# The constant row of an MLP's output: kept four times over and written by one matmul of 512 columns

## The chip, the cores and the metric

One Trainium2 chip; the program runs on one of its cores. A core has five engines that run side by side, each through its own instructions in order: TensorE (PE: matmuls; the profile lists its weight loads apart, as PEld), VectorE (DVE), ScalarE (ACT), GpSimd (POOL) and SyncE (SP, which here issues transfers). They wait for each other through semaphores. SBUF is the memory on the core that all of them read; PSUM is the one that TensorE writes, in banks of 512 float32 columns by 128 partitions. The metric is the time of the whole program on the device in microseconds (us); lower is better.

## The reference

`x` is 32 batches of 128 rows of 128 numbers. Two gated parts are added to it, the second working on what the first made:

```python
x = x + tanh(g_xattn[0]) * xattn(layernorm(x), ctx_1024, ctx_1024, mask, W1, b1, W2, b2)
x = x + tanh(g_ffn[0])   * ffn(layernorm(x), w1, b1, w2, b2)

# xattn(q, k, v): both q and k go through the same two linear maps
qk   = einsum(qp, kp) / sqrt(128) + mask        # 128 x 120 per batch
out  = einsum(softmax(qk), v)

# ffn: 128 -> 512 -> 128, in fixed point
xq   = clip(round(x * 16), -128, 127) / 16      # weights and biases: * 64, / 64
h    = relu(fixed_quant(xq @ w1q.T + b1q))      # again * 16 and 8 bits
out  = h @ w2q.T + b2q
```

Both normalisations have no learned scale. The part that is changed makes the row that is the same for every one of the 128 x 32 output rows of `ffn`: the bias `b2q`, less a correction that comes from the way in which the kernel holds its 8-bit numbers.

## The kernel before, in words

The 32 batches ("tiles", 128 rows by 128 columns each) are worked on in nine groups of 2, 4, 4, 4, 4, 4, 4, 4 and 2 (`TILES`). Group g goes through these stages: statistics of x (DVE, `stats1`), their roots (POOL, `roots`), normalising (POOL or DVE), transposing (PE, `transpose_x`), copying out of PSUM (ACT), scores (PE), adding the mask and taking the row extremes (DVE, `row_maxima`), exponentials (ACT), transposing the probabilities (PE, `transpose_probs`, L452), scaling and copying them (ACT, L563), the product with v (PE, `attend`, L459), adding it to x (DVE, `residual`, L675), second statistics (DVE) and roots (POOL), quantising (POOL, L365), transposing (PE, `transpose_xq`, L474), copying (ACT, L570), the hidden layer (PE, `hidden`, four matmuls into four banks, L485), its relu (ACT L581 or DVE L702, one instruction per bank), the output layer (PE, `mlp_out`) and the result (DVE, `result`, L711), which SP stores.

The order of the stages on each engine is written out by hand: `DUE` gives each stage of each group a number, and `schedule` sorts an engine's stages by it. Each engine so works on several groups at once, and what ties the engines together are the semaphores: rings of 3 to 5 buffers in SBUF, and single banks in PSUM that the next group reuses. `bank_A` takes the transposed probabilities of a group and then its product with v, so `transpose_probs` of group g waits until `residual` of group g-1 has read the bank (`x2_done`). `bank_O` takes the output layer, so `mlp_out` of group g waits until `result` of group g-1 has read it (`y_dve`).

The 8-bit activations are held as the low byte of a 16-bit number whose high byte is constant, so each number read as bf16 is 128 too large. The product of that excess with the weights does not depend on the row. `fold_base` (L402) computes it once on PE, with the bias, into 64 partitions of `bank_O`. `copy_base` (ACT, L531) rounds it to 16 bits into `base_h`, and `split_base` (DVE, L652) replaces the copy on partitions 32 to 63 by what the rounding lost, so that the two halves together hold the row precisely. `units_h` is the matrix of 64 x 128 with 256 everywhere. In `mlp_out` a product of `units_h` and `base_h` writes the row into all 128 partitions of `bank_O` ahead of the sum over the four chunks of h: one matmul per tile (L495), then 4 x TILES[g] matmuls of 128 columns (L500).

`copy_base` and `split_base` run once, at 21.3 us and 21.6 us of the span; the matmuls of L495 stand in each of the nine groups, from 24.7 us to 57.5 us.

Of the kernel before, what the change touches and what calls it, by code (L numbers as in the profile page):

```python
# [7 lines left out]
ALU = mybir.AluOpType  # L8
# [3 lines left out]
F16 = mybir.dt.float16  # L12
# [15 lines left out]
TILES = [2, 4, 4, 4, 4, 4, 4, 4, 2]  # L28
# [76 lines left out]
def block_of(name):  # L105
    return name[0], int(name[1:] or 0)


def flamingo_gated_block(nc, feed, rows, out, D, K, HID):
# [4 lines left out]
    TG = max(TILES)  # L114
# [9 lines left out]
    with ExitStack() as es:  # L124
        def sb(name, shape, dt=F32):
            return es.enter_context(nc.sbuf_tensor(name, shape, dt))

        def pb(name, shape, dt=F32):
            return es.enter_context(nc.psum_tensor(name, shape, dt))

        def sem(name):
            return es.enter_context(nc.semaphore(name))
# [11 lines left out]
        for n, names in enumerate(LOADS):  # L144
            for name in names.split():
                kind, g = block_of(name)
# [22 lines left out]
        fb1_q = sb("fb1_q", [P, C])  # L169
        fb2_8 = sb("fb2_8", [1, D], I8)  # L170
        fb2_q = sb("fb2_q", [1, D], BF16)
        base_h = sb("base_h", [2 * 32, D], F16)
        less_base = sb("less_base", [P, 2 * 32], BF16)
        sixteen_h = sb("sixteen_h", [1, 2 * 32], BF16)
        units_h = sb("units_h", [2 * 32, P], F16)
# [45 lines left out]
        bank_O = pb("bank_O", [P, N])  # L221
# [11 lines left out]
        def wait_block(engine, name):  # L233
# [5 lines left out]
        gate_mm, fold_mm, fold_cp, quant8, bias8, quantd, w1_up, corr_mm, corr_cp, base_cp = (  # L239
            sem(n) for n in ("gate_mm", "fold_mm", "fold_cp", "quant8", "bias8", "quantd", "w1_up", "corr_mm",  # L240
                                                            "corr_cp", "base_cp"))
# [14 lines left out]
        def wait_chunk(engine, c, g):  # L256

            if RELU_ACT[c][g]:
                engine.wait_ge(h_act[c], RELU_ACT[c].before(g + 1))
            else:  # L260
                engine.wait_ge(h_dve[c], RELU_DVE[c].before(g + 1))
# [22 lines left out]
        def tile(j):  # L284
            return slice(j * D, (j + 1) * D)
# [6 lines left out]
        def cols(g, n=D):  # L292
            return slice(0, TILES[g] * n)
# [86 lines left out]
        def _(pe):  # L380
# [107 lines left out]
            def mlp_out(g):  # L488
                if g == 0:
                    pe.wait_ge(consts, 4)  # L490
                    pe.wait_ge(base_cp, 1)
                else:
                    pe.wait_ge(y_dve, g)
                for j in range(TILES[g]):
                    nc.tensor.matmul(bank_O[:, tile(j)], units_h[:, :], base_h[:, :], start=(j == 0), stop=False)  # L495
                for c in range(C):
                    wait_chunk(pe, c, g)
                    for j in range(TILES[g]):
                        at = slice(c * N + j * D, c * N + (j + 1) * D)
                        mm = nc.tensor.matmul(bank_O[:, tile(j)], h16[g % MLP_RING][:, at].bitcast(BF16),  # L500
                                              w2_q[:, c * D:(c + 1) * D], start=False,
                                              stop=(j == TILES[g] - 1 and c == C - 1))
                mm.then_inc(o_ready, 1)
# [3 lines left out]
                     transpose_x=transpose_x, project_keys=project_keys, scores=scores,  # L507
                     transpose_probs=transpose_probs, attend=attend, transpose_xq=transpose_xq,
                     hidden=hidden, mlp_out=mlp_out)

        @block.scalar
        def _(act):
# [15 lines left out]

            def copy_base():
                act.wait_ge(corr_mm, 1)  # L530
                nc.scalar.copy(base_h[:, :], bank_O[0:64, 0:D]).then_inc(corr_cp, 1)  # L531

            def copy_keys(g):
                if g == 0:
# [37 lines left out]
            def relu(c):  # L572
                def stage(g):
# [5 lines left out]
                    if g >= MLP_RING:  # L579
# [4 lines left out]

            schedule(once=dict(round_bias=round_bias, gate=gate,
                               copy_base=copy_base),
                     copy_xT=copy_xT, copy_keys=copy_keys, exponentials=exponentials, copy_probsT=copy_probsT,
                     copy_xqT=copy_xqT, **{f"relu{c}": (relu(c), RELU_ACT[c]) for c in range(C)})

        @block.vector  # L590
        def _(dve):
# [57 lines left out]

            def split_base():  # L650
                dve.wait_ge(corr_cp, 1)
                nc.vector.tensor_tensor(base_h[32:64, :], bank_O[32:64, 0:D], base_h[32:64, :],  # L652
                                        ALU.subtract).then_inc(base_cp, 1)

            def row_maxima(g):
                i = g % RING
# [49 lines left out]
            def result(g):  # L706
                if g == 0:
# [6 lines left out]
            schedule(once=dict(fold_cp1=fold_cp1, fold_cp2=fold_cp2, negate_mask=negate_mask,  # L714
                               round_weights=round_weights, widen_w1=widen_w1,
                               split_base=split_base),
                     stats1=stats1, normalise_dve=(normalise_dve, XN_DVE), row_maxima=row_maxima,
                     reciprocals=reciprocals, residual=residual, stats2=stats2, quantise_dve=(quantise_dve, XQ_DVE),
# [47 lines left out]
```

## Time and profile before

| what | us |
|---|---|
| median of three runs (63.62, 63.79, 63.90) | 63.79 |
| the profiled execution, its own time | 63.01 |
| its span, from the first to the last instruction | 61.1 |
| PE busy / DVE busy | 55.8 / 51.1 |
| ACT busy / POOL busy | 47.6 / 45.3 |
| all 32 matmuls of L495, by their busy time | 3.3 |
| `copy_base` / `split_base`, one instruction each | 0.25 / 0.28 |

The span is the stretch in which instructions run; the rest of an execution's own time (1.9 us here) lies around it. An engine's busy time is the union of its instructions. A matmul's listed duration holds the way through the array, during which the next ones already run, so that neighbouring matmuls overlap: what one of them takes from its engine is the distance from its start to the next one's start. On DVE and ACT neighbouring instructions overlap too, by less. The granted clock of TensorE is full in the whole span.

### The profile page before, as it was taken

How to read it: one execution, taken by the hardware profiler on the slowest of the kernel's cores; microseconds unless marked ns; L12 is line 12 of the kernel's file. 1: busy time of each engine (PE TensorE's matmuls, PEld its weight loads, DVE VectorE, ACT ScalarE, POOL GpSimd, SP SyncE). 2: the span in 40 equal slices, each digit the busy share in tenths (PEclk: the TensorE clock that was granted, in tenths of full speed). 3: DMA queues.
4: the chain of work that ended last, by engine and by line, in shares of the span. 5: the costliest groups of instructions: out<-in, count | busy, mean ns of one | idle time of the engine just before them, and what ended most of it. 6: DMA issues, size and time to landing. Idle time of an engine off the chain costs nothing.

```text
span 61.1 us, 1713 instructions
## 1 busy us (share of the span) xinstructions
PE 55.8 (91%) x516; PEld 45.5 (74%) x521; DVE 51.1 (83%) x216; ACT 47.6 (78%) x132; POOL 45.3 (74%) x92
## 2 busy tenths in 40 slices
PE   3999999999998999999999999999999999959720
PEld 3999965998776879868894998798798487818310
DVE  4669796999888989899999999999799968991730
ACT  0810088995997899999999999999999898785700
POOL 4999999999999997989899999479049693070000
PEclk9999999999999999999999999999999999999999
DMA  0899999999999500020004000040040031404042
GB/s 0 207 321 374 340 368 392 401 382 387 394 367 374 201 12 5 16 86 0 0 0 172 0 0 0 16 172 0 0 172 0 0 134 48 172 0 172 0 172 86
DMA packets 5483, 9.08 MB, mean 148 GB/s; under 512 B 610, under 2 KB 2659, under 8 KB 5475
## 3 DMA queue, kind: packets, MB, share of 16 engines
q1 hardware_dynamic: 5328, 8.85, 40.5%
q10 hardware_dynamic: 146, 0.13, 0.7%
q8 instruction: 4, 0.07, 0.4%
q14 instruction: 5, 0.03, 0.1%
HBM read 6.88 MB, written 2.10 MB: 147 GB/s over the span
## 4 chain that ended last, share of the span: by engine, by line
POOL 48%; issue 16%; PE 14%; DVE 12%; DMA 4%; POOLq 1%
POOL rs L347 21%; POOL xq L365 16%; POOL xn L355 11%; DMA feed_sb<-in_feed 4%; DVE st L601 4%; DVE y_sb L711 3%; PE bank_O L500 3%; DVE feed_sb L675 2%; PE bank_A L452 2%; DVE ve L604 2%; PE bank_A L459 1%; PE bank_S L443 1%; PE bank_T L434 1%; PE bank_T L419 1%; PE bank_H L474 1%
## 5 line engine op out<-in xcount | busy, mean ns | idle before, releaser
L347 POOL TENSOR_TENSOR rs<-ve,half 128x4 f32<-128x4 f32 (+2 forms) x17 | 16.7, 986 | 7.3 <-DVE nm L606 7.2
L581 ACT ACTIVATE h<-bank_H,fb_q 128x512 int8<-128x512 f32 (+1 forms) x26 | 15.3, 648 | 2.3 <-PE bank_H L485 1.9
L365 POOL TENSOR_SCALAR xq<-feed_sb,nm,rs 128x128 int8<-128x128 f32 x30 | 13.5, 464 | 0.8
L601 DVE BATCH_NORM_STATS2 st<-feed_sb 128x6 f32<-128x256 f32 x32 | 12.3, 420 | 0.9 <-DMA feed_sb<-in_feed 0.8
L554 ACT ACTIVATE pr<-sc,mn 128x120 f32<-128x120 f32 x32 | 12.3, 393 | 0.3 <-DVE mn L663 0.2
L355 POOL TENSOR_SCALAR xn<-feed_sb,nm,rs 128x128 f32<-128x128 f32 x25 | 11.2, 459 | 0.5
L443 PEld LDWEIGHTS bank_S<-kpT,xaT 128*128 128x128 f32 x64 | 8.2, 191 | 2.2 <-issue 2.0
L675 DVE SCALAR_TENSOR_TENSOR feed_sb<-bank_A,rec,feed_sb 128x128 f32<-128x128 f32 x32 | 9.1, 343 | 0.6 <-issue 0.4
L711 DVE SCALAR_TENSOR_TENSOR y_sb<-bank_O,tg_out,feed_sb 128x512 f32<-128x512 f32 (+1 forms) x9 | 6.2, 691 | 3.5 <-PE bank_O L500 3.1
L459 PE MATMUL bank_A<-feed_sb,prT 120*128 120x128 f32 x64 | 8.9, 278 | 0.0
L500 PE MATMUL bank_O<-w_q,h 128*128 128x128 bf16 x128 | 8.8, 220 | 0.0
L459 PEld LDWEIGHTS bank_A<-feed_sb,prT 120*128 120x128 f32 x64 | 7.9, 191 | 1.0 <-ACT prT L563 0.7
L443 PE MATMUL bank_S<-kpT,xaT 128*128 128x120 f32 x64 | 8.7, 276 | 0.0
L546 ACT ACTIVATE xaT<-bank_T 128x512 f32<-128x512 f32 (+1 forms) x9 | 4.9, 548 | 4.4 <-PE bank_T L434 4.3
L500 PEld LDWEIGHTS bank_O<-w_q,h 128*128 128x128 bf16 x128 | 7.2, 98 | 1.1
L663 DVE CUSTOM_DVE_ANT_0 sc<-bank_S,mask_neg 128x120 f32<-128x120 f32 x32 | 7.1, 275 | 0.7 <-PE bank_S L443 0.7
L485 PE MATMUL bank_H<-xqT,w_q 128*128 128x512 bf16 (+1 forms) x31 | 7.3, 352 | 0.3
L702 DVE TENSOR_SCALAR h<-bank_H,fb_q 128x512 int8<-128x512 f32 (+1 forms) x10 | 6.7, 667 | 0.1
L383 PE MATMUL bank_H<-zeros_h 128*128 128x128 bf16 x70 | 5.7, 254 | 1.0 <-POOL zeros_h L325 1.0
L563 ACT ACTIVATE prT<-bank_A,tg 120x512 f32<-120x512 f32 (+1 forms) x9 | 5.8, 648 | 1.0 <-PE bank_A L452 0.6
L554 ACT ACTIVATION_READ_ACCUMULATOR pr<-sc,mn 128x1 f32 x32 | 6.3, 198 | 0.0
L383 PEld LDWEIGHTS bank_H<-zeros_h 128*128 128x128 bf16 x70 | 5.4, 118 | 1.0 <-POOL zeros_h L325 1.0
(72 smaller groups left out, 83.3 us busy)
## 6 DMA issues: line engine op xcount, KB each, us to landing
feed_sb<-in_feed SPq DMA_DIRECT2D x14, 256.0 KB, 6.1
out_y<-y_sb SPq DMA_DIRECT2D x7, 256.0 KB, 2.0
feed_sb<-in_feed SPq DMA_DIRECT2D x7, 240.0 KB, 5.9
feed_sb<-in_feed SPq DMA_DIRECT2D x1, 514.0 KB, 5.7
feed_sb<-in_feed SPq DMA_DIRECT2D x4, 128.0 KB, 5.8
out_y<-y_sb SPq DMA_DIRECT2D x2, 128.0 KB, 1.8
feed_sb<-in_feed SPq DMA_DIRECT2D x1, 180.0 KB, 3.9
feed_sb<-in_feed ACTq DMA_DIRECT2D x1, 129.0 KB, 2.9
```

What stands on the lines that cost most here:

```text
L347: nc.gpsimd.tensor_tensor(rs[:, cols], ve[:, cols], half[:, 0:cols.stop - cols.start], ALU.pow).then_inc(rs_done, 1)
L355: nc.gpsimd.tensor_scalar(xn[g % RING][:, tile(j)], x_of(g, j), nm1[:, of(g, j, 1)], rs[:, root_cols(1, g, j)], ALU.add, ALU.mult).then_in ...
L365: nc.gpsimd.tensor_scalar(low_byte(xq16[g % MLP_RING], tile(j)), x_of(g, j), nm2[:, of(g, j, 1)], rs[:, root_cols(2, g, j)], ALU.add, ALU. ...
L383: nc.tensor.matmul(bank_H[3][:, 0:P], zeros_h[:, :], zeros_h[:, :], start=True, stop=True)
L443: mm = nc.tensor.matmul(bank_S[:, j * K:(j + 1) * K], xaT[g % RING][:, tile(j)], kpT[g % KEY_RING][:, j * K:(j + 1) * K], start=True, stop ...
L459: mm = nc.tensor.matmul(bank_A[:, tile(j)], prT[g % RING][:, tile(j)], v_of(g, j), start=True, stop=True)
L500: mm = nc.tensor.matmul(bank_O[:, tile(j)], h16[g % MLP_RING][:, at].bitcast(BF16), w2_q[:, c * D:(c + 1) * D], start=False, stop=(j == TI ...
L554: nc.scalar.activation(pr[i][:, j, :], sc[i][:, j, :], ACT.Exp, scale=-1.0, bias=mn[:, of(g, j, 1)], accum_out=den[:, of(g, j, 1)]).then_i ...
L581: nc.scalar.activation(low_byte(h16[g % MLP_RING], hcols(c, g)), bank_H[c][:, cols(g)], ACT.Relu, bias=fb1_q[:, c:c + 1]).then_inc(h_act[c ...
L601: nc.vector.bn_stats(both, pair).then_inc(st_done, 1)
L675: nc.vector.scalar_tensor_tensor(out=x_of(g, j), in0=bank_A[:, tile(j)], scalar=rec[:, of(g, j, 1)], in1=x_of(g, j), op0=ALU.mult, op1=ALU ...
L711: nc.vector.scalar_tensor_tensor(out=y_sb[:, of(g)], in0=bank_O[:, cols(g)], scalar=tg_out[:, 0:1], in1=fed(f"x{g}"), op0=ALU.mult, op1=AL ...
```

## The change

`base_h` has room for the row once per tile of a group (64 x 4 x 128 in place of 64 x 128). The two instructions that fill it write all four copies: each reads its source in PSUM four times over (a broadcast along a new middle dimension), so each works on 512 elements per partition in place of 128. `mlp_out` then writes the row into all tiles of the group by one matmul of 512 columns (256 in the two groups of 2 tiles).

```diff
-        base_h = sb("base_h", [2 * 32, D], F16)
+        base_h = sb("base_h", [2 * 32, TG, D], F16)
...
-                for j in range(TILES[g]):
-                    nc.tensor.matmul(bank_O[:, tile(j)], units_h[:, :], base_h[:, :], start=(j == 0), stop=False)
+                nc.tensor.matmul(bank_O[:, cols(g)], units_h[:, :], base_h[:, 0:TILES[g], :], start=True, stop=False)
...
-                nc.scalar.copy(base_h[:, :], bank_O[0:64, 0:D]).then_inc(corr_cp, 1)
+                nc.scalar.copy(base_h[:, :, :], bank_O[0:64, 0:D].unsqueeze(1).broadcast_to([64, TG, D])).then_inc(corr_cp, 1)
...
-                nc.vector.tensor_tensor(base_h[32:64, :], bank_O[32:64, 0:D], base_h[32:64, :],
-                                        ALU.subtract).then_inc(base_cp, 1)
+                nc.vector.tensor_tensor(base_h[32:64, :, :], bank_O[32:64, 0:D].unsqueeze(1).broadcast_to([32, TG, D]),
+                                        base_h[32:64, :, :], ALU.subtract).then_inc(base_cp, 1)
```

No instruction changes its place on any engine; line numbers from L495 on are one lower in the changed kernel. On PE, the last groups of the program, with + and - for the changed kernel and the one before:

```order
 L485 MATMUL bank_H<-xqT,w_q 128x512 x4
 L474 MATMUL bank_H<-ident_h,xq_2 128x128 x2
-L495 MATMUL bank_O<-base_h,units_h 128x128 x4
-L500 MATMUL bank_O<-w_q,h_1 128x128 x16
+L494 MATMUL bank_O<-base_h,units_h 128x512
+L499 MATMUL bank_O<-w_q,h_1 128x128 x16
 L485 MATMUL bank_H<-xqT,w_q 128x256 x4
-L495 MATMUL bank_O<-base_h,units_h 128x128 x2
-L500 MATMUL bank_O<-w_q,h_2 128x128 x8
+L494 MATMUL bank_O<-base_h,units_h 128x256
+L499 MATMUL bank_O<-w_q,h_2 128x128 x8
```

Four matmuls (two in the last group) became one in the same place; nothing around them moved. On DVE, where `split_base` stands, before, with the semaphores that each waits for:

```order
84 L702 TENSOR_SCALAR h_0<-bank_H,fb_q 128x256 [waits bytes_up,bytes_pool,quantd,h_ready]
85 L652 TENSOR_TENSOR base_h<-bank_O,base_h 32x128 [waits corr_cp]
86 L675 SCALAR_TENSOR_TENSOR feed_sb<-bank_A,rec,feed_sb 128x128 [waits xn_pool,xn_dve,pv_ready,rec_done]
87 L675 SCALAR_TENSOR_TENSOR feed_sb<-bank_A,rec,feed_sb 128x128 x3
88 L601 BN_STATS st<-feed_sb 128x6 [waits load_in19]
89 L601 BN_STATS st<-feed_sb 128x6
```

and the same place in the changed kernel:

```order
84 L701 TENSOR_SCALAR h_0<-bank_H,fb_q 128x256 [waits bytes_up,bytes_pool,quantd,h_ready]
85 L651 TENSOR_TENSOR base_h<-bank_O,base_h 32x512 [waits corr_cp]
86 L674 SCALAR_TENSOR_TENSOR feed_sb<-bank_A,rec,feed_sb 128x128 [waits xn_pool,xn_dve,pv_ready,rec_done]
87 L674 SCALAR_TENSOR_TENSOR feed_sb<-bank_A,rec,feed_sb 128x128 x3
88 L600 BN_STATS st<-feed_sb 128x6 [waits load_in19]
89 L600 BN_STATS st<-feed_sb 128x6
```

Only the size of one instruction differs (32x128, now 32x512). It waits for `corr_cp`, which `copy_base` on ACT raises.

## Rows read from the trace of the kernel before

**Rows 1.** Busy time by stretch: us of the stretch, then each engine's, TensorE's granted clock.

```profile
core 0: us, PE busy (x) PEld busy (x) DVE busy (x) ACT busy (x) POOL busy (x), PEclk, DMA share, GB/s
23.00:29.00 6.00, 5.94 (x51) 4.96 (x51) 5.67 (x28) 5.81 (x17) 5.30 (x11) 1.00 0.08 27
29.00:36.00 7.00, 6.94 (x67) 5.85 (x67) 6.86 (x35) 6.88 (x19) 6.65 (x13) 1.00 0.10 37
...
43.00:55.00 12.00, 11.08 (x115) 8.25 (x114) 10.66 (x33) 10.88 (x23) 6.35 (x11) 1.00 0.18 67
```

**Rows 2.** Waits: engine line <- releaser: us in total, times, longest.

```profile
POOL rs L347 <- DVE nm L606: 7.2, 7, 2.6
DVE y_sb L711 <- PE bank_O L500: 3.1, 4, 1.4
```

**Rows 3.** Timeline of PE, group 6's output layer: start, us, line, form, count.

```profile
51.74 0.39 PE L474 MATMUL bank_H<-ident_h,xq 128*128 128x128 bf16 x4
52.06 0.39 PE L495 MATMUL bank_O<-base_h,units_h 64*128 64x128 f16 x4
52.39 1.07 PE L500 MATMUL bank_O<-w_q,h 128*128 128x128 bf16 x16
```

**Rows 4.** Timeline of PE, last group.

```profile
57.50 0.28 PE L495 MATMUL bank_O<-base_h,units_h 64*128 64x128 f16 x2 [0.41 <-DVE y_sb L711]
57.72 0.74 PE L500 MATMUL bank_O<-w_q,h 128*128 128x128 bf16 x8
```

**Rows 5.** Single matmuls: L495 (shortest, median, longest ns) and a run of 512 columns.

```profile
L495 PE MATMUL bank_O<-base_h,units_h x32: 216/216/227, 24.7 to 57.6; 64*128 64x128 f16 x32
L485 PE MATMUL bank_H<-xqT,w_q x31: 272/379/379, 20.4 to 56.8; 128*128 128x512 bf16 x23, 128*128 128x256 bf16 x8
47.49 1.03 PE L485 MATMUL bank_H<-xqT,w_q 128*128 128x512 bf16 x4
```

**Rows 6.** Timeline of ACT and DVE around the two instructions that fill `base_h`.

```profile
21.32 0.25 ACT L531 CAST base_h<-bank_O 64x128 f16<-64x128 f32 x1
21.46 0.40 ACT L554 ACTIVATE pr<-sc,mn 128x120 f32<-128x120 f32 x1
21.60 0.28 DVE L652 TENSOR_TENSOR base_h<-bank_O,base_h 32x128 f16<-32x128 f32 x1
22.03 1.13 DVE L675 SCALAR_TENSOR_TENSOR feed_sb<-bank_A,rec,feed_sb 128x128 f32<-128x128 f32 x4
```

**Rows 7.** Groups by form: us busy, mean ns of one.

```profile
L570 ACT CAST xqT<-bank_H 128x512 bf16<-128x512 int8 x7 | 4.1, 588 | 0.1
L570 ACT CAST xqT<-bank_H 128x256 bf16<-128x256 int8 x2 | 0.8, 376 | 0.3 <-PE bank_H L474 0.3
L711 DVE SCALAR_TENSOR_TENSOR y_sb<-bank_O,tg_out,feed_sb 128x512 f32<-128x512 f32 x7 | 5.3, 750 | 2.6 <-PE bank_O L500 2.4
L711 DVE SCALAR_TENSOR_TENSOR y_sb<-bank_O,tg_out,feed_sb 128x256 f32<-128x256 f32 x2 | 1.0, 484 | 0.9 <-PE bank_O L500 0.7 <-issue 0.2
```

**Rows 8.** Timeline of PE's weight loads, at the waits for `residual`.

```profile
22.58 0.86 PEld L443 LDWEIGHTS bank_S<-kpT,xaT 128*128 128x128 f32 x7 [0.21 <-issue]
23.35 0.47 PEld L452 LDWEIGHTS bank_A<-ident,pr 128*120 128x120 f32 x4
```

**Rows 9.** Timeline: ACT and DVE when they next wait for PE.

```profile
23.46 0.60 PE L452 MATMUL bank_A<-ident,pr 128*120 128x128 f32 x4
24.10 0.69 ACT L563 ACTIVATE prT<-bank_A,tg 120x512 f32<-120x512 f32 x1
24.87 0.62 PE L500 MATMUL bank_O<-w_q,h 128*128 128x128 bf16 x8
25.59 0.48 DVE L711 SCALAR_TENSOR_TENSOR y_sb<-bank_O,tg_out,feed_sb 128x256 f32<-128x256 f32 x1 [0.22 <-issue]
```

**Rows 10.** Timeline, `residual` of group 4 and the weight load that it releases.

```profile
32.41 1.13 DVE L675 SCALAR_TENSOR_TENSOR feed_sb<-bank_A,rec,feed_sb 128x128 f32<-128x128 f32 x4
33.59 0.59 PEld L452 LDWEIGHTS bank_A<-ident,pr 128*120 128x120 f32 x4 [0.38 <-DVE feed_sb L675]
```

## The prediction

> **What bounds the kernel now.** I read the busy time by stretch first. From 23 us to 36 us PE is busy for 12.88 of 13 us, DVE for 12.53, ACT for 12.69, and POOL for 11.95 [rows 1]. All at once look full, so a busy share names no bound, and the waits come next. POOL waits 7.2 us for DVE's second statistics, in 7 waits of up to 2.6 us, so POOL is ahead of the others and sets nothing. DVE's longest waits, 3.1 us in 4 cases, are for the last matmul of the output layer, L500 [rows 2]. PE itself stands still only in short waits: the longest that the timeline shows between 22 us and 43 us is behind `residual` (L675), at 33.59 us [rows 10]. PE, ACT and DVE thus go round in a closed ring, and PE is the one with the least air in it. In such a ring a pause of any of the three that reaches PE is not made good later, and time taken out of PE's own stream is gained as long as the ring is PE's.
>
> The changed matmuls stand in that stream nine times; the two longer instructions stand once each, at 21.3 and 21.6 us, just ahead of the stretch in which the ring is tightest. So the sum has one small gain, nine times over, and one loss.
>
> **The gain on PE.** In group 6 the four matmuls of L495 start at 52.06 us and the first of L500 starts at 52.39 us, so they take 0.33 us from PE [rows 3]. One of L495 lasts 0.216 us [rows 5] and the four together 0.39, so they start (0.39 - 0.216) / 3 = 0.058 us apart. The fourth starts at +0.174, yet L500 comes only 0.156 us after it, not 0.058: going from 64 rows of the array to 128 costs 0.156 - 0.058 = 0.098 us. It stands after L474 too, on the way in: L474 starts at 51.74 and L495 at 52.06, 0.32 us for four matmuls [rows 3]. The change removes no such break. What replaces the four is one matmul of 512 columns. The hidden layer has that form: four in 1.03 us, one lasting 0.379, so (1.03 - 0.379) / 3 = 0.217 us apart [rows 5]. The new stretch is 0.217 + 0.098 = 0.315 us in place of 0.33: a gain of 0.015 us. For the two groups of two tiles I take half of the columns' time: 0.109 + 0.098 = 0.207 us in place of 57.72 - 57.50 = 0.22 [rows 4], also a gain of some 0.013 us. Over nine groups that is 7 x 0.015 + 2 x 0.013 = 0.13 us. All columns still have to stream; only the joints between the matmuls go. The 23 weight loads that go (32 become 9) were already beside matmuls, for starts 0.058 us apart are hardly more than 128 columns need where 512 need 0.217, a quarter of which is 0.054.
>
> The bounds of this term: nothing, if each group's first L500 keeps its distance to the start of L495; and on the other side, if the break of 0.098 us and the joints both vanish behind a longer matmul, 0.33 - 0.217 = 0.113 us for seven groups and 0.22 - 0.109 = 0.111 for two, 1.01 us in all. The two 128-column cases on either side of L495 both show the break, so I take the end near 0.13.
>
> The Trainium skill ("TensorE: Matmul & The Clock Gate", section "Back-to-back issue gap") says that in a real stream of weight loads and matmuls one of 128 columns takes about 81 ns and one of 512 about 131 ns. By that rule a group of four would gain 4 x 81 - 131 = 193 ns, about 1.5 us in all, as an estimate. The trace does not agree: it has 58 ns and 217 ns for the two sizes.
>
> **The cost on ACT.** `copy_base` takes 0.247 us for 128 elements (the row shows 0.25 [rows 6]). ACT's copy out of PSUM to 16 bits, L570, takes 0.376 for 256 and 0.588 for 512 elements [rows 7], 0.212 for 256 elements more. So 384 more elements cost 384 x 0.212 / 256 = 0.32 us. Four times over is the upper bound, +0.75; nothing would be the lower one, if a repeated source were read only once, which no row suggests. ACT runs on with the exponentials of group 3, at 21.46 us, 0.32 us later, up to L563, which starts at 24.10 us just behind the end of PE's L452 (23.46 + 0.60 = 24.06) [rows 6, 9]. It is waiting for PE there, so ACT's own delay is covered if PE is as late as that; it is, as the next part shows.
>
> **The cost on DVE.** `split_base` waits for `copy_base` (ACT ends at 21.57, DVE starts at 21.60 [rows 6]), so it starts 0.32 us later. Its own length goes from 0.28 us by 384 elements; DVE's operation on a PSUM bank with two inputs takes 0.484 for 256 and 0.750 for 512 [rows 7], so 384 x 0.266 / 256 = 0.40 us more. It ends at 21.60 + 0.32 + 0.28 + 0.40 = 22.60 in place of 21.88. Behind it in DVE's queue stands `residual` of group 2, which began at 22.03 us [rows 6], because its product arrived only then. DVE can start an instruction about 0.09 us before the listed end of the last, so it may now begin at 22.51, 0.48 us later; 0.24 us of the 0.72 are absorbed by that wait.
>
> Who waits for `residual`: PE's L452 of group 3, since both use one bank. The four parts of `residual` end at 22.03 + 1.13 = 23.16, and L452's first weight load starts at 23.35 [rows 6, 8]. In the later case where PE really waits, the load comes 0.05 us after the end (33.54 and 33.59 [rows 10]). New: 23.16 + 0.48 + 0.05 = 23.69, so PE starts 0.34 us late; 0.14 us more are absorbed. From there the delay is handed round: ACT's L563 waits for that L452, and DVE's L711 at 25.59 us waits for L500, which ends at 24.87 + 0.62 = 25.49 [rows 9]. Later groups do the same: L711 waits for L500 in 4 long waits of 3.1 us together [rows 2]. POOL's waits of 7.2 us for DVE are not shortened, since DVE is late by the same amount. Nothing in the ring that has stayed on time is waited for, so I let 0.34 us reach the end.
>
> **The sum.** Eight of the nine gains come after the pause, about 0.12 us, and the one in front of L711 at 25.59 adds 0.013; I take all 0.13 as on the path, because PE's stream is what the ring waits for. +0.34 - 0.13 = +0.21 us. Against the profiled execution: 63.01 + 0.21 = 63.22 us. The median of the runs is 63.79, 0.78 us above that execution, so the time to expect is 63.79 + 0.21 = 64.0 us, 0.3% slower. This kernel's measurement can tell about 0.5% (0.32 us) from no change, so the likeliest verdict is no change.
>
> **The rivals.**
>
> *The pause is absorbed further on.* If the later waits between DVE, ACT and PE hold some play that the rows do not show, the 0.34 us vanish and only PE's gain is left: 63.79 - 0.13 = 63.66 us, no change. For it: from 43 to 55 us PE is busy for only 11.08 of 12 us [rows 1], so there is air. Against it: that air is PE's wait for ACT and DVE, which are as late as PE. Chance 0.2, mostly for part of the pause.
>
> *The pause is passed on in full: slower.* The place is DVE between 21.6 and 22.5 us. Its price is 0.32 + 0.40 = 0.72 us, of which I let two gaps absorb 0.38 (0.24 ahead of `residual`, 0.14 ahead of L452). If DVE's and PE's listed starts hide semaphore or decode time that stays behind the longer instruction, or if the repeated source is read more slowly than a plain one, up to all of it comes through: 63.79 + 0.72 - 0.13 = 64.38 us. It decides from the point at which the two instructions together grow by over 0.83 us in place of 0.72, or the gaps absorb under 0.27 of 0.38: then the sum is over +0.32. For it: the ring is full on all engines [rows 1]. Against it: both gaps are plain in the timelines. Chance 0.3, much of it only a little over the bound.
>
> *The break behind L495 goes with the joints: faster.* If 64-row weights and 128-row weights need a fixed time after the load and not after the matmul, L500's load hides behind 512 columns, and PE gains up to 1.01 us: 63.79 + 0.34 - 1.01 = 63.12 us. For it: no row has a 512-column matmul just ahead of such a change of rows. Against it: that the break follows matmuls of different kinds, L474 and L495, at the same size. Chance 0.08.
>
> **How the numbers follow.** The forecast (+0.21, give or take 0.1) has 0.42. With the rivals' 0.2, 0.3 and 0.08 that makes 1. Faster by over 0.5%: the third rival and a little of noise, 0.1. Slower by over 0.5%: the second, and the upper edge of the forecast, 0.36. Within 0.5%: the rest, 0.54. The range reaches down to the first rival less 0.1 for the spread of the runs (63.55) and up to the second (64.4); it leaves out the third.
>
> **What would show it.** In the changed kernel's profile: the copy on ACT at about 0.57 us and the subtraction on DVE at about 0.68; `residual` of group 2 starting near 22.5 us, the weight load of L452 near 23.7 and L711 of group 0 near 25.9, all some 0.3 to 0.5 later; POOL's waits for DVE about 7.2 us still; from L494 to L499 0.31 us in the groups of four; and the last L711 some 0.2 us later than before. The prediction is wrong if L494 to L499 is near 0.22 us, if the two instructions grow by clearly more or less than 0.7 us together, or if a delay at 23.7 us is gone by 43 us without a wait of PE that has become shorter.

## The result and the profile after

In 22 runs of each, the changed kernel took 64.11 us (median, 63.48 to 64.56) and the kernel before 63.70 us (63.09 to 64.28). The ratio is 1.0066, with a 95% interval of 1.0035 to 1.0098: slower by 0.42 us, 0.22 to 0.62. The prediction was 64.0 us, 0.21 us slower, in a range of 63.55 to 64.4; the measured median lies in it. The direction was right and the size half. (The medians are of all executions; the ratios, here and below, leave out those that a slower state had made over 1.5% longer than the fastest of their kernel.)

The two profiled executions can't be subtracted as they are. The one after has a span of 62.3 us, 1.2 us more than before, and 0.81 us of that stand ahead of the first changed instruction: `copy_base` starts at 22.13 us, and at 21.32 us before. (Experiment 7 shows where that comes from; it differs from execution to execution of the same instructions.) So all times below are read as distances from the start of `copy_base`, written +x.

Timeline of ACT, DVE and the weight loads in the changed kernel (start, us, engine, line, form, count, idle time before it and its releaser):

```profile
22.13 0.57 ACT L530 CAST base_h<-bank_O 64x512 f16<-64x512 f32 x1
22.60 0.40 ACT L553 ACTIVATE pr<-sc,mn 128x120 f32<-128x120 f32 x1
22.73 0.68 DVE L651 TENSOR_TENSOR base_h<-bank_O,base_h 32x512 f16<-32x512 f32 x1
23.45 1.13 DVE L674 SCALAR_TENSOR_TENSOR feed_sb<-bank_A,rec,feed_sb 128x128 f32<-128x128 f32 x4
24.62 0.41 PEld L452 LDWEIGHTS bank_A<-ident,pr 128*120 128x120 f32 x4 [0.37 <-DVE feed_sb L674]
24.63 0.65 PE L452 MATMUL bank_A<-ident,pr 128*120 128x128 f32 x4 [0.18 <-DVE feed_sb L674]
25.32 0.69 ACT L562 ACTIVATE prT<-bank_A,tg 120x512 f32<-120x512 f32 x1 [0.19 <-PE bank_A L452]
26.80 0.48 DVE L710 SCALAR_TENSOR_TENSOR y_sb<-bank_O,tg_out,feed_sb 128x256 f32<-128x256 f32 x1
```

These rows show the pause travel. The copy takes 0.57 us (0.25 before [rows 6]), the subtraction 0.68 (0.28 before). `residual` of group 2 starts at +1.32 (+0.71 before), L452's weight load at +2.49 (+2.03 before [rows 8]), now with a wait for L674 that was not there, and the first result at +4.67 (+4.27 before [rows 9]). PE's own waiting is the plain sign: its weight loads stand idle for 0.37 us and its matmuls for 0.18, where before it ran from L443 straight into L452.

Timeline of PE, the changed kernel, group 6 and the last group, and all matmuls of L494 (shortest, median, longest in ns):

```profile
52.92 0.39 PE L474 MATMUL bank_H<-ident_h,xq 128*128 128x128 bf16 x4
53.24 0.39 PE L494 MATMUL bank_O<-base_h,units_h 64*128 64x512 f16 x1
53.56 1.07 PE L499 MATMUL bank_O<-w_q,h 128*128 128x128 bf16 x16
...
58.67 0.28 PE L494 MATMUL bank_O<-base_h,units_h 64*128 64x256 f16 x1 [0.41 <-DVE y_sb L710]
58.88 0.75 PE L499 MATMUL bank_O<-w_q,h 128*128 128x128 bf16 x8
```

```profile
L494 PE MATMUL bank_O<-base_h,units_h x9: 279/386/387, 25.9 to 58.7; 64*128 64x512 f16 x7, 64*128 64x256 f16 x2
```

From L494 to L499 it is 0.32 us, where it was 0.33 [rows 3], and 0.21 in the last group, where it was 0.22 [rows 4]. Read to the nanosecond the change is from 327 to 319 and from 215 to 212 ns, so all nine groups gain 7 x 0.008 + 2 x 0.003 = 0.06 us.

The results (L711, now L710) of the nine groups, as distances from the copy's start, and their difference:

| group | 0 | 1 | 2 | 3 | 4 | 5 | 6 | 7 | 8 |
|---|---|---|---|---|---|---|---|---|---|
| before | 4.27 | 9.48 | 16.92 | 21.96 | 26.99 | 29.32 | 32.18 | 35.38 | 37.18 |
| after | 4.67 | 9.87 | 17.30 | 22.34 | 27.37 | 29.68 | 32.54 | 35.73 | 37.54 |
| later by | 0.40 | 0.39 | 0.38 | 0.38 | 0.38 | 0.36 | 0.36 | 0.35 | 0.36 |

The pause of 0.40 us is there at the first result and goes down by 0.04 us over the nine groups. The last row agrees with the measured 0.42 us (0.22 to 0.62).

### The profile page after: what moved, and what is told of

Its sections match the earlier page's. It is cut to its first block, busy times and chain, and to the rows that moved or that the text cites. A ratio compares the mean times of both kernels' runs of the same rounds, so it can differ in the third digit from the quotient of the medians.

```text
span 62.3 us, 1667 instructions
## 1 busy us (share of the span) xinstructions
PE 56.9 (91%) x493; PEld 45.7 (73%) x498; DVE 51.8 (83%) x216; ACT 47.9 (77%) x132; POOL 45.8 (73%) x92
## 4 chain that ended last, share of the span: by engine, by line
PE 40%; POOL 28%; issue 13%; DVE 12%; ACT 1%; POOLq 1%; DVEq 0%
POOL xq L365 13%; POOL rs L347 11%; PE bank_H L383 10%; PE bank_S L443 5%; PE bank_H L419 5%; PE bank_T L434 4%; DVE feed_sb L674 3%; DVE st L600 3%; PE bank_A L459 3%; PE bank_A L452 3%; DVE y_sb L710 3%; PE bank_O L499 3%; POOL xn L355 2%; PE bank_O L494 1%; PE bank_T L419 1%
## 5 line engine op out<-in xcount | busy, mean ns | idle before, releaser
L443 PEld LDWEIGHTS bank_S<-kpT,xaT 128*128 128x128 f32 x64 | 8.2, 191 | 2.2 <-issue 2.0
L674 DVE SCALAR_TENSOR_TENSOR feed_sb<-bank_A,rec,feed_sb 128x128 f32<-128x128 f32 x32 | 9.1, 343 | 0.4 <-issue 0.3
L710 DVE SCALAR_TENSOR_TENSOR y_sb<-bank_O,tg_out,feed_sb 128x512 f32<-128x512 f32 (+1 forms) x9 | 6.2, 690 | 3.2 <-PE bank_O L499 3.0
L499 PE MATMUL bank_O<-w_q,h 128*128 128x128 bf16 x128 | 8.8, 220 | 0.0
L443 PE MATMUL bank_S<-kpT,xaT 128*128 128x120 f32 x64 | 8.7, 276 | 0.0
L499 PEld LDWEIGHTS bank_O<-w_q,h 128*128 128x128 bf16 x128 | 7.2, 98 | 1.9 <-issue 1.6
L383 PE MATMUL bank_H<-zeros_h 128*128 128x128 bf16 x70 | 6.7, 279 | 1.0 <-POOL zeros_h L325 1.0
L383 PEld LDWEIGHTS bank_H<-zeros_h 128*128 128x128 bf16 x70 | 6.3, 132 | 1.1 <-POOL zeros_h L325 1.0
L562 ACT ACTIVATE prT<-bank_A,tg 120x512 f32<-120x512 f32 (+1 forms) x9 | 5.8, 647 | 1.0 <-PE bank_A L452 0.8
```

Source lines behind the costliest of these rows:

```text
L383: nc.tensor.matmul(bank_H[3][:, 0:P], zeros_h[:, :], zeros_h[:, :], start=True, stop=True)
L443: mm = nc.tensor.matmul(bank_S[:, j * K:(j + 1) * K], xaT[g % RING][:, tile(j)], kpT[g % KEY_RING][:, j * K:(j + 1) * K], start=True, stop ...
L674: nc.vector.scalar_tensor_tensor(out=x_of(g, j), in0=bank_A[:, tile(j)], scalar=rec[:, of(g, j, 1)], in1=x_of(g, j), op0=ALU.mult, op1=ALU ...
L710: nc.vector.scalar_tensor_tensor(out=y_sb[:, of(g)], in0=bank_O[:, cols(g)], scalar=tg_out[:, 0:1], in1=fed(f"x{g}"), op0=ALU.mult, op1=AL ...
```

## The experiments

**1. The longer fill alone.**

```diff
 # on the changed kernel
-nc.tensor.matmul(bank_O[:, cols(g)], units_h[:, :], base_h[:, 0:TILES[g], :], start=True, stop=False)
+for j in range(TILES[g]):
+    nc.tensor.matmul(bank_O[:, tile(j)], units_h[:, :], base_h[:, 0, :], start=(j == 0), stop=False)
```

> The two longer instructions alone: base_h is filled four times over, and the output layer still writes its row by one matmul of 128 columns per tile, all from the first copy. My theory (the loss is the pause that the fill puts into TensorE's stream, and little of it is made good later): ScalarE's copy 0.57 us, VectorE's subtraction 0.68 us, the first residual of group 2 starts 1.3 us after the copy's start (0.71 before), the weight load of L452 2.5 us after it (2.03 before), and the run is 0.4 to 0.5 us slower than before, ratio 1.007. Rival one (the loss lies in the one wide matmul, whose 512 columns of 16-bit data cost more than four times 128): no change here, ratio 1.000. Rival two (most of the pause is absorbed, and what was measured is spread between builds): under 0.2 us.

Measured: 64.02 us, ratio 1.012 (1.0068 to 1.0172). The timeline:

```profile
22.35 0.56 ACT L531 CAST base_h<-bank_O 64x512 f16<-64x512 f32 x1
22.95 0.68 DVE L652 TENSOR_TENSOR base_h<-bank_O,base_h 32x512 f16<-32x512 f32 x1
23.66 1.13 DVE L675 SCALAR_TENSOR_TENSOR feed_sb<-bank_A,rec,feed_sb 128x128 f32<-128x128 f32 x4
24.84 0.42 PEld L452 LDWEIGHTS bank_A<-ident,pr 128*120 128x120 f32 x4 [0.36 <-DVE feed_sb L675]
...
59.93 0.48 DVE L711 SCALAR_TENSOR_TENSOR y_sb<-bank_O,tg_out,feed_sb 128x256 f32<-128x256 f32 x1 [0.66 <-PE bank_O L500]
```

`residual` at +1.31, the weight load at +2.49, the last result at +37.58, 0.40 us later than before. The fill makes the whole loss: rival one, which blames the wide matmul, is out, and so is rival two (under 0.2 us). (The distances expected here were read from the changed kernel's profile, so their agreement proves little; that the loss stays without the wide matmul is the finding.) The ratio's interval lies a little above these 0.40 us (0.6%): it holds the spread of the start too (experiment 7), which the distances leave out, and I take the distances as the finer measure.

**2. The one wide matmul alone**, with no longer fill: it reads the one copy over and over.

```diff
 # on the kernel before
-for j in range(TILES[g]):
-    nc.tensor.matmul(bank_O[:, tile(j)], units_h[:, :], base_h[:, :], start=(j == 0), stop=False)
+nc.tensor.matmul(bank_O[:, cols(g)], units_h[:, :], base_h[:, :].unsqueeze(1).broadcast_to([64, TILES[g], D]), start=True, stop=False)
```

> The one wide matmul alone: base_h keeps one copy of the row, and the matmul of 512 (256) columns reads it four times (twice) over, by a repeat of stride 0 on its moving side. My theory: from the row's matmul to the first of the chunk matmuls 0.31 to 0.32 us in a group of four, 0.33 before, so 0.01 to 0.015 us gained nine times, 0.1 us in all, ratio 0.998, which a measurement can hardly tell from no change. Rival one (the wide matmul is what costs): slower than before by 0.3 us or more. Rival two (the row change of the array hides behind 512 columns): that distance falls to 0.22 us and the run is up to 0.9 us faster.

Measured: 63.57 us, ratio 1.0009 (0.9965 to 1.0052).

```profile
52.11 0.39 PE L474 MATMUL bank_H<-ident_h,xq 128*128 128x128 bf16 x4
52.43 0.39 PE L494 MATMUL bank_O<-base_h,units_h 64*128 64x512 f16 x1
52.75 1.07 PE L499 MATMUL bank_O<-w_q,h 128*128 128x128 bf16 x16
```

The same 0.32 us as with four real copies, so reading one copy four times costs TensorE nothing. The last result stands at +37.12 in place of +37.18: 0.06 us gained, the sum of the nine small steps, and far below what the runs can tell. Both rivals are out: the wide matmul neither costs nor hides the break behind itself. It also makes the fourfold fill unnecessary.

**3 and 4. One half of the fill each**, with four matmuls from the first copy.

```diff
 # 3, on experiment 1: VectorE on the first copy alone
-nc.vector.tensor_tensor(base_h[32:64, :, :], bank_O[32:64, 0:D].unsqueeze(1).broadcast_to([32, TG, D]),
-                        base_h[32:64, :, :], ALU.subtract).then_inc(base_cp, 1)
+nc.vector.tensor_tensor(base_h[32:64, 0, :], bank_O[32:64, 0:D],
+                        base_h[32:64, 0, :], ALU.subtract).then_inc(base_cp, 1)
 # 4, on experiment 1: ScalarE on the first copy alone
-nc.scalar.copy(base_h[:, :, :], bank_O[0:64, 0:D].unsqueeze(1).broadcast_to([64, TG, D])).then_inc(corr_cp, 1)
+act.wait_ge(bytes_up, MLP_RING + HBYTES_DVE + 1)
+nc.scalar.copy(base_h[:, 0, :], bank_O[0:64, 0:D]).then_inc(corr_cp, 1)
...
+nc.vector.memset(base_h[:, :, :], 0.0).then_inc(bytes_up, 1)
```

> Of the two longer instructions only ScalarE's: it fills all four copies, VectorE subtracts on the first copy alone, and four matmuls read that. Read by distances from the copy's start. My theory (the pause is the sum of both on one chain, copy, subtraction, residual, less what two gaps absorb): the subtraction ends 0.32 us later (+0.88), so the residual starts at about +0.92 in place of +0.71, the weight load of L452 at +2.09 in place of +2.04, and the last result is 0.05 us later than before. Since both gaps are spent by the first 0.27 us, the half is far cheaper than half of 0.40. Rival (cost in proportion): +0.18 us at the end.

> Only VectorE's: ScalarE copies once, VectorE subtracts on four copies (three of them hold zeros from a memset at the start, and nothing reads them), four matmuls read the first. My theory: the subtraction ends at +0.96, the residual starts at +1.00, L452's weight load at +2.17, and the last result 0.1 us later than before. With the other half (0.05) that is 0.15 us, where both together cost 0.40 us. Rival (cost in proportion): +0.22 us at the end.

Measured: ratios 1.0043 (0.9994 to 1.0091) and 1.0069 (1.0029 to 1.0108). Those do not tell the two apart; the distances do. (For 4 the ratio's lower end, 0.3%, is above the 0.1% of the distances. Whether its memset at the start or the spread of the start makes up the rest was not tested.) First 3, then 4:

```profile
21.48 0.57 ACT L531 CAST base_h<-bank_O 64x512 f16<-64x512 f32 x1
22.39 1.13 DVE L675 SCALAR_TENSOR_TENSOR feed_sb<-bank_A,rec,feed_sb 128x128 f32<-128x128 f32 x4
23.47 0.65 ACT L539 ACTIVATE kpT<-bank_T,wk_neg 128x480 f32<-128x480 f32 x1
23.57 0.42 PEld L452 LDWEIGHTS bank_A<-ident,pr 128*120 128x120 f32 x4
24.17 0.42 PEld L434 LDWEIGHTS bank_T<-ident,xn 128*128 128x128 f32 x4 [0.18 <-ACT kpT L539]
24.37 0.68 ACT L563 ACTIVATE prT<-bank_A,tg 120x512 f32<-120x512 f32 x1
24.67 0.39 PE L474 MATMUL bank_H<-ident_h,xq 128*128 128x128 bf16 x4
...
58.83 0.48 DVE L711 SCALAR_TENSOR_TENSOR y_sb<-bank_O,tg_out,feed_sb 128x256 f32<-128x256 f32 x1 [0.66 <-PE bank_O L500]
```

```profile
21.29 0.25 ACT L532 CAST base_h<-bank_O 64x128 f16<-64x128 f32 x1
22.29 1.13 DVE L677 SCALAR_TENSOR_TENSOR feed_sb<-bank_A,rec,feed_sb 128x128 f32<-128x128 f32 x4
23.47 0.42 PEld L452 LDWEIGHTS bank_A<-ident,pr 128*120 128x120 f32 x4
...
58.56 0.48 DVE L713 SCALAR_TENSOR_TENSOR y_sb<-bank_O,tg_out,feed_sb 128x256 f32<-128x256 f32 x1 [0.66 <-PE bank_O L500]
```

VectorE's half does what was expected: weight load at +2.18, last result at +37.27, 0.09 us late. ScalarE's half missed: its weight load is at +2.09 as expected, yet its last result is at +37.35, 0.17 us late in place of 0.05. The row that shows why is L434, the transposes that follow L452 on PE. They write `bank_T`, which ScalarE's L539 (the copy of the keys) has to have read first. Before, L539 ended well ahead of them:

```profile
22.98 0.65 ACT L539 ACTIVATE kpT<-bank_T,wk_neg 128x480 f32<-128x480 f32 x1
23.79 0.47 PEld L434 LDWEIGHTS bank_T<-ident,xn 128*128 128x128 f32 x4
```

It ended at +2.31 and L434's weight load started at +2.47, with no wait. Now ScalarE is 0.32 us late: L539 ends at +2.64, and the weight load waits for it and starts at +2.69. From L474 on (+3.19; before it started at 24.34 us, +3.02) all of PE is 0.17 us late, which is the loss at the end. L563 is late too, by 0.11 us (+2.89, before 24.10 - 21.32 = +2.78 [rows 9]), too little for the 0.17. So the pause has two ways into PE: through `residual` to L452, and through ScalarE's queue and L539 to L434, just behind it. In the changed kernel the first is the longer and covers the second: L538 there ends at 24.77 us and L434's weight load starts at 25.01 without a wait.

One number holds the first way together. The two instructions together grow by 0.72 us in experiment 1, by 0.40 with VectorE's half alone and by 0.74 + 0.94 = 1.68 with eight copies (experiment 5). The last result is later by 0.40, 0.09 and 1.36 us: each time the growth less 0.32 us. ScalarE's half alone, 0.32 us, would by this way have cost nothing, and L452's first matmul is indeed on time (23.63 - 21.48 = +2.15; before +2.14 [rows 9]). So the halves do not add up to the whole (0.17 and 0.09 us alone, 0.40 us together): the slack of a chain is spent once.

**5. Twice the fill.** Eight copies, four matmuls from the first.

```diff
 # on experiment 1
-base_h = sb("base_h", [2 * 32, TG, D], F16)
+base_h = sb("base_h", [2 * 32, 2 * TG, D], F16)
 # and TG -> 2 * TG in the two broadcasts
```

> The fill of eight copies in place of four, with the row still written by four matmuls from the first copy. If all beyond the two gaps reaches the end, every further us counts in full: ScalarE 1.0 us, VectorE 1.2 us, together 0.97 us more than with four copies, so L452's weight load at about +3.45 (2.49 with four copies), and every later result 1.35 to 1.4 us later than in the kernel before (0.40 with four copies). Rival (there is play in the ring further on, and the 0.05 us lost between L452 and the first result is its beginning): clearly under 1.3 us at the last result.

Measured: 64.90 us in two runs, ratio 1.0232 (1.0151 to 1.0313).

```profile
21.36 0.99 ACT L531 CAST base_h<-bank_O 64x1024 f16<-64x1024 f32 x1
22.38 1.22 DVE L652 TENSOR_TENSOR base_h<-bank_O,base_h 32x1024 f16<-32x1024 f32 x1 [0.77 <-ACT base_h L531]
23.63 1.13 DVE L675 SCALAR_TENSOR_TENSOR feed_sb<-bank_A,rec,feed_sb 128x128 f32<-128x128 f32 x4
24.81 0.41 PEld L452 LDWEIGHTS bank_A<-ident,pr 128*120 128x120 f32 x4 [1.33 <-DVE feed_sb L675]
...
59.91 0.48 DVE L711 SCALAR_TENSOR_TENSOR y_sb<-bank_O,tg_out,feed_sb 128x256 f32<-128x256 f32 x1 [0.66 <-PE bank_O L500]
```

The weight load is at +3.45, 0.96 us later than with four copies, and the last result at +38.55, 0.97 us later. Between 25 us and the end nothing of it is given back. That settles the first rival of the prediction: there is no play further on for a pause that enters here. (Two executions are few for the ratio; the distances carry this reading.)

**6. All 128 rows.** The breaks ahead of L495 and behind it were the largest thing found on PE, and the change leaves them. The Trainium skill bears on them: "TensorE: Matmul & The Clock Gate", section "LDWEIGHTS (loading the stationary operand)", says that a load of few rows takes as long as one of 128 rows. The durations agree (94 ns for 64 rows, 98 for 128), so that rule by itself would give no break.

```diff
 # on the kernel before
-base_h = sb("base_h", [2 * 32, D], F16)
+base_h = sb("base_h", [P, D], F16)
-units_h = sb("units_h", [2 * 32, P], F16)
+units_h = sb("units_h", [P, P], F16)
...
+nc.vector.memset(base_h[64:128, :], 0.0).then_inc(bytes_up, 1)
...
+pe.wait_ge(bytes_up, MLP_RING + HBYTES_DVE + 1)
...
-nc.scalar.copy(base_h[:, :], bank_O[0:64, 0:D]).then_inc(corr_cp, 1)
+nc.scalar.copy(base_h[0:64, :], bank_O[0:64, 0:D]).then_inc(corr_cp, 1)
```

> On the kernel before: units_h and base_h are given all 128 partitions, the 64 new ones of base_h zero (written by one memset on VectorE at the start), so the row's matmuls use all 128 rows of the array, as the chunk matmuls around them do; still four matmuls of 128 columns. Theory (the 0.098 us on either side of L495 are the price of going between 64 and 128 rows): both breaks go, from L495 to L500 0.23 us in place of 0.33, and L474 to L495 0.23 in place of 0.32, so 0.19 us for each of nine groups, up to 1.7 us on TensorE's path, and the run is 1.0 to 1.7 us faster, ratio 0.973 to 0.985. Rival (the breaks come from the change of type, 16-bit float to bf16): they stay, and the run is as before, ratio 1.000.

> Both edits that take time out of TensorE's stream and none that adds a longer fill: all 128 rows, and one wide matmul that reads one copy of the row with a repeat of stride 0. If the breaks go with the rows: 1.1 to 1.8 us faster than before, 0.1 us more than with 128 rows alone, ratio 0.972 to 0.983. If they don't: 0.1 us faster, ratio 0.998. If the repeat on the moving side is slow, the wide matmul lasts longer than 0.387 us and this run is slower than the one with 128 rows alone.

Measured: 62.37 us, ratio 0.9865 (0.9808 to 0.9922), and with the wide matmul on top 62.49 us, 0.9882 (0.9825 to 0.9939). PE in group 6, with 128 rows and four matmuls:

```profile
51.58 0.39 PE L474 MATMUL bank_H<-ident_h,xq 128*128 128x128 bf16 x4
51.80 0.39 PE L496 MATMUL bank_O<-base_h,units_h 128*128 128x128 f16 x4
...
52.02 1.18 PE L501 MATMUL bank_O<-w_q,h 128*128 128x128 bf16 x16
```

0.22 us from L474 to L496 (0.32 before [rows 3]) and 0.22 to L501 (0.33): both breaks are gone, though the type still changes from bf16 to 16-bit float and back. It is the rows, not the type. Per group 0.2 us leave PE's stream, 1.7 us over nine (in the last group the break ahead lies in a wait); at the last result it is 1.24 us (+35.94 in place of +37.18). The runs show less than was expected: 0.9 us (0.5 to 1.2) in place of 1.0 to 1.7, and with the wide matmul 0.7 us in place of 1.1 to 1.8. The wide matmul adds 0.02 us to the distances (+35.92), which the runs cannot see; it lasts 0.38 us, so the repeat is not slow.

The gain does not come evenly. The results of the nine groups are earlier by 0.17, 0.28, 0.62, 0.83, 0.83, 1.03, 1.11, 1.24 and 1.24 us. Up to group 3 nearly all of the 0.2 us per group arrives, in the last five groups only 0.41 of some 0.9. There PE also waits for GpSimd, which quantises. The one such wait that the timeline lists is at the last group's transposes, in the kernel before and then with 128 rows:

```profile
55.05 0.27 PE L474 MATMUL bank_H<-ident_h,xq 128*128 128x128 bf16 x2 [0.73 <-POOL xq L365]
54.89 0.27 PE L474 MATMUL bank_H<-ident_h,xq 128*128 128x128 bf16 x2 [0.79 <-POOL xq L365]
```

The wait grows by 0.06 us as PE gets faster. What keeps the gain back in the groups before it was not traced. PE in the last group also waits 0.41 us for the result before it, as it did.

**7. What differs ahead of the change.**

```diff
-FILLERS = [36, 4]
+FILLERS = [20, 4]
```

> The kernel before with 20 in place of 36 matmuls on zeros behind the first fold. It asks what differs between executions ahead of the change: the copy starts at 21.32 us in the profile before and at 22.13 in the one after. Theory: the 36 matmuls run at half clock until the clock rises, which comes between 3.8 and 6.8 us in the profiles so far, and TensorE's first transpose stands behind them (7.08 us with the rise at 3.77, 8.26 with the rise at 6.29). With 16 fewer, that transpose comes up to 1.2 us earlier and the run is 0.4 to 1.2 us faster. Rival one: with fewer of them the clock rises later and the run is slower. Rival two: the transfers or GpSimd set the start anyway, and there is no change.

Measured: 63.25 us, ratio 0.9961 (0.9929 to 0.9992). Timeline of PE at the start, before, then the changed kernel, then this one:

```profile
4.25 2.17 PE L383 MATMUL bank_H<-zeros_h 128*128 128x128 bf16 x36
7.08 0.44 PE L434 MATMUL bank_T<-ident,xn 128*128 128x128 f32 x2
```

```profile
4.69 2.94 PE L383 MATMUL bank_H<-zeros_h 128*128 128x128 bf16 x36
8.26 0.44 PE L434 MATMUL bank_T<-ident,xn 128*128 128x128 f32 x2
```

```profile
4.69 1.59 PE L383 MATMUL bank_H<-zeros_h 128*128 128x128 bf16 x20
7.08 0.44 PE L434 MATMUL bank_T<-ident,xn 128*128 128x128 f32 x2
```

The same 36 matmuls on zeros take 2.17 us in one execution and 2.94 in the other. Busy time between 4.3 and 6.2 us, before and after:

```profile
4.30:6.20 1.90, 1.90 (x37) 1.90 (x35) 1.80 (x12) 0.00 (x0) 1.66 (x4) 1.00 1.01 364
```

```profile
4.30:6.20 1.90, 1.90 (x18) 1.83 (x18) 1.80 (x12) 0.00 (x0) 1.66 (x4) 1.00 1.01 345
```

Between 4.3 and 6.2 us PE has 37 of them in the first and 18 in the second (those under way at an edge are counted). From start to start they stand 0.056 us apart in the first and 0.107 us in the second: 128 columns at the upper of the clock's two levels, 2.4 GHz, and at the lower, 1.2 GHz. The clock's column says 1.00 in both, and so does the remark ahead of the prediction that the granted clock is full in the whole span; it is not at the start, and there the matmuls' starts are what to read. The trace's record of the risen clock begins at 3.77 us before and at 6.29 us after; PE had run matmuls with hardly a pause from 1.0 us on in both. Everything stands behind them: the first transpose is 1.18 us later, and 0.81 of that is left at `copy_base`.

The other traces agree. In the nine with 36 of these matmuls, whichever edit they hold, a later rise goes with a later copy:

| clock rises at (us) | 3.63 | 3.77 | 3.79 | 4.26 | 4.32 | 4.78 | 6.29 | 6.42 | 6.77 |
|---|---|---|---|---|---|---|---|---|---|
| `copy_base` starts at (us) | 21.29 | 21.32 | 21.36 | 21.48 | 21.51 | 21.72 | 22.13 | 22.18 | 22.35 |

With 20 of them the transpose comes at 7.08 us and the copy at 21.40 although the clock rose only at 5.33. The gain, 0.25 us, is less than the 0.4 to 1.2 expected. The table says why it has to be in many executions: where the rise is early, the copy starts at 21.3 us with 36 of them too. What then sets the start was not tested.

**8. The two gains together.** Experiment 6 with four matmuls, and 20 fillers.

> Both edits that made the kernel before faster by themselves: all 128 rows of the array for the row's matmuls (ratio 0.9865) and 20 in place of 36 matmuls on zeros at the start (0.9961). They act in different stretches, the second before the copy starts and the first behind it. If they add up: ratio 0.983, 1.1 us faster. If the start is spent again in the ring: 0.9865 as with the rows alone.

Measured: 62.04 us (61.93 to 62.20), ratio 0.976 (0.9709 to 0.9811), 1.5 us faster than before (1.2 to 1.8), where the two apart make 1.1. They add up at the least. In its trace the copy starts at 21.34 us and the last result stands at +35.96, 1.23 us earlier than before, as with the rows alone; where the rest of the 1.5 us lies was not looked into. It beats both kernels, and so does experiment 6 alone.

## Why the prediction came out right, and where it was off

*What bounds the kernel.* Right where the change acts, too simple further on. A pause that enters the ring at 24 us is not made good: experiment 5 put 0.96 us more into it and got 0.97 us out 35 us later. That PE sets the pace holds up to 43 us or so, where time taken out of PE arrived in full (experiment 6). Behind it GpSimd is part of the ring, which I had said sets nothing: under half of what PE saved arrived there, PE waits 0.73 us for it, and the chain of work that ended last, in the profile of the kernel before, lies on it for nearly half of the span:

```profile
POOL 48%; issue 16%; PE 14%; DVE 12%; DMA 4%; POOLq 1%
```

Its waits for VectorE (7.2 us [rows 2], 7.8 after) do not show that it sets nothing: an engine that waits for one neighbour can be the one that the next neighbour waits for. The sum did not suffer, since the pause passes through GpSimd as well.

*The gain on PE.* Right in kind, half in size: 0.06 us in place of 0.13, of which 0.04 are seen at the last result. The step was (1.03 - 0.379) / 3 and 0.33, numbers of two decimals, whose difference of 0.015 us has the size of their rounding. The break after the matmul was rightly kept (0.32, not 0.22 us), and the third rival with it refuted; so is the rule that I weighed against it, the Trainium skill's ("TensorE: Matmul & The Clock Gate", section "Back-to-back issue gap"), by which a group of four would have gained 0.19 us and which gained 0.008.

*The cost on ACT.* 0.57 us was forecast and measured. That ACT's own delay is covered holds in the changed kernel, for L562 waits 0.19 us for L452. But the forecast looked only at where ACT waits for PE, and left out where PE waits for ACT: L434 for L539. Experiment 3 shows that this way alone costs 0.17 us; it is covered only because PE is late by more.

*The cost on DVE.* The subtraction's 0.68 us was right, its absorption was not. I let `residual` start 0.09 us before the subtraction's listed end; it starts just after it (23.41 and 23.45). The step "DVE can start an instruction about 0.09 us before the listed end of the last" failed at this place. It is not that `residual` waits for semaphores: it has the same four waits in every group, and in group 7 of the kernel before it starts 0.09 us ahead of the end:

```profile
51.50 0.75 DVE L702 TENSOR_SCALAR h<-bank_H,fb_q 128x512 int8<-128x512 f32 x1
52.16 0.60 DVE L675 SCALAR_TENSOR_TENSOR feed_sb<-bank_A,rec,feed_sb 128x128 f32<-128x128 f32 x2
```

Behind the subtraction it starts 0.03 us after the end in each of the six traces in which its product was there by then, with 128, 512 and 1024 elements. Why just there stays open. So the first gap absorbed 0.11 us and not 0.24, and `residual` was 0.61 us late and not 0.48.

*At L452* the load was 0.46 us late and not 0.34. Some of it came back at once: a load ahead of time stands 0.11 us before its matmul (23.35 and 23.46 [rows 8, 9]), a late one 0.01 us (24.62 and 24.63), so the first matmul is 0.36 us late. The four of L452 then take 0.65 us in place of 0.60, which makes 0.40 us, and with that the first result is late.

*The sum:* 0.40 - 0.04 = 0.36 us at the last result, forecast 0.34 - 0.13 = 0.21. The mechanism was the forecast one; two terms were mis-sized, both in the same direction: what the gaps absorb (0.32 us and not 0.38) and the gain (0.04 and not 0.13). So the range held, but the forecast of +0.21, give or take 0.1, did not, and the verdict called likeliest, no change, was not the one that came: the measured 0.42 us lies past the bound of 0.32 that I had given it. The second rival was to decide from 0.32 us on, if the gaps absorbed under 0.27; they absorbed more than that, and it was the missing gain that took the sum over the bound.

## What to carry to other kernels

Where three engines are full, look at the once-only instructions too: 0.7 us of extra work in two of them, on one chain just ahead of the ring, cost over six times what nine savings brought. Follow a delay out of every engine that it touches, and not only along the chain that is longest: the second way (through L539) shows only once the first is short. A wide matmul can read a repeated row itself with a stride of 0, so that no engine has to write the copies. And before counting matmuls, look at the distances between unlike ones: here the breaks between 64 and 128 rows were worth some twenty times the joints that the change removed.

## What the runs showed of the hardware

- Going from matmuls on 128 rows to matmuls on 64 rows and back cost TensorE 0.10 us each way (0.15 in place of 0.055 us from start to start), with weights of the same number of columns; zero-padding to 128 rows removed both, 1.24 us at the last result and a ratio of 0.9865 in the runs. Behind a matmul of 512 columns the break is the same (0.32 us and, with 128 rows, 0.22).
- A moving operand with a repeat of stride 0 ran at the speed of a plain one: 0.32 us to the next matmul for 512 columns in both (experiment 2 and the changed kernel).
- A repeated source in PSUM was as dear as a plain one on ScalarE and VectorE, by what plain copies and sums cost per element [rows 7]: 0.57 us and 0.68 us for 512 elements, 0.99 and 1.22 us for 1024.
- The time at which TensorE's clock rose differed from execution to execution of the same opening instructions, 3.6 us to 6.8 us in nine traces, and the start of the copy went with it, 21.3 to 22.4 us.
- On VectorE an instruction that nothing holds up starts some 0.08 us ahead of the listed end of the one before, on ScalarE some 0.10 us; behind the subtraction (a VectorE instruction on 32 partitions) the next started 0.03 us after it, in six traces, for a reason that stays open.
